# The hand-over from attention to experts: earlier counts, a tile table over partitions, 20 idle products in place of 60

## The edit

Four things move. In the last group the two counts go from steps 5 and 15 to steps 2 and 12, and the logits, exponentials and turns that feed them go one to three steps earlier. The table of tiles, before 72 values along each partition's row, is laid over the partitions, one tile each, and the number of tiles of an expert is made by a shift in place of 26 comparisons; the wide comparison that `last_kept` also needs moves behind the maxima. SyncE reads the places of chunk 1 after the rows of chunk 0 have been sent for, not before. The idle products go from 60, 4 and 10 to 20, 2 and 8.

```diff
-        "last": ["", "", "", "l", "", "c", "", "", "", "", "l", "", "", "", "", "c", ""],
+        "last": ["", "", "c", "l", "", "", "", "", "l", "", "", "", "c", "", "", "", ""],
...
-        "last": {1: "X2", 3: "post", 8: "X3"},
+        "last": {1: "X2", 3: "post", 7: "X3"},
...
-                    e = sp.value_load(tile_at[0:1, 1, t:t + 1], min_val=0, max_val=E - 1)
+                    e = sp.value_load(tile_at[t:t + 1, 1:2], min_val=0, max_val=E - 1)
...
-            ahead = [row_places(0)]
+            ahead = row_places(0)
             load_weights(0)
-            ahead.append(row_places(1))
             for q in range(KT):
                 sp.wait_ge(put_done[q], 16 * QN * B)
-            for k in range(2):
-                load_rows(k, ahead[k])
+            load_rows(0, ahead)
+            load_rows(1, row_places(1))
             load_weights(1)
...
-            keep_busy(60)
+            keep_busy(20)
             pe.wait_ge(ends_own, 1)
...
-            keep_busy(4)
+            keep_busy(2)
             pe.wait_ge(ends_max, 1)
...
-            keep_busy(10)
+            keep_busy(8)
             turn_in(0)
...
-                    if kind == "last" and j in (2, 12):
-                        exp_piece((2, 12).index(j))
+                    if kind == "last" and j in (1, 10):
+                        exp_piece((1, 10).index(j))
...
                     if j == 5:
                         ln_mean(im, 1, 3)
                         ln_centre(im, 1, 3)
-                    if j == 6:
                         ln_squares(im, 1, 3)
                         ln_var(im, 1, 3)
-                    if j == 7:
+                    if j == 6:
                         for part in range(4):
...
-                    if kind == "last" and j == 11:
+                    if kind == "last" and j == 9:
                         dve.wait_ge(a_used, base + 3 * ONE)
                         choose_piece(1)
...
                 dve.tensor_reduce(end_max[:], ps_m[0:E, 0:P], AX.X, ALU.max).then_inc(ends_max, 1)
+                order.then(dve.tensor_tensor(less, tiles_at[:].unsqueeze(2).to_broadcast([P, TILES, E]),
+                                             needs[:, 1, :].unsqueeze(1).to_broadcast([P, TILES, E]), ALU.is_ge))
                 dve.wait_ge(ends_full, 1)
...
-                order.then(dve.tensor_tensor(cmp, total[:].unsqueeze(2).to_broadcast([P, E, ROUNDS]),
-                                             steps[:].unsqueeze(1).to_broadcast([P, E, ROUNDS]), ALU.is_gt))
-                order.then(dve.tensor_reduce(needs[:, 0, :], cmp, AX.X, ALU.add))
+                order.then(dve.tensor_scalar(needs_i[:], total[:], float(TILE - 1), None, ALU.add))
+                order.then(dve.tensor_scalar(needs_i[:], needs_i[:], TILE.bit_length() - 1, None, ALU.arith_shift_right))
+                order.then(dve.tensor_copy(needs[:, 0, :], needs_i[:]))
                 square = less[:, 0:E, :]
                 order.then(dve.tensor_tensor(square, upto[:], needs[:, 0, :].unsqueeze(1).to_broadcast([P, E, E]), ALU.mult))
                 order.then(dve.tensor_reduce(needs[:, 1, :], square, AX.X, ALU.add))
-                order.then(dve.tensor_tensor(less, tiles_at[:].unsqueeze(2).to_broadcast([P, TILES, E]), each(needs[:, 1, :]), ALU.is_ge))
-                order.then(dve.tensor_reduce(tile_t[:, 0, :], less, AX.X, ALU.add))
-                order.did(dve.tensor_scalar(tile_at[:, 1, :], tile_t[:, 0, :], float(E - 1), None, ALU.min))
-                order.then(dve.tensor_tensor(less2, less, each(needs[:, 0, :]), ALU.mult))
-                order.then(dve.tensor_reduce(tile_t[:, 1, :], less2, AX.X, ALU.add))
-                order.then(dve.scalar_tensor_tensor(out=tile_t[:, 1, :], in0=tile_t[:, 1, :], scalar=-1.0, in1=tiles_at[:], op0=ALU.mult, op1=ALU.add))
+                order.then(dve.tensor_scalar(has[:, 0, :], needs[:, 1, :], tile_no[:, 0:1], None, ALU.is_le))
+                order.then(dve.tensor_tensor(has[:, 1, :], has[:, 0, :], needs[:, 0, :], ALU.mult))
+                order.then(dve.tensor_reduce(tile_t[:], has[:], AX.X, ALU.add))
+                order.did(dve.tensor_scalar(tile_at[:, 1:2], tile_t[:, 0:1], float(E - 1), None, ALU.min))
+                order.then(dve.scalar_tensor_tensor(out=tile_t[:, 1:2], in0=tile_t[:, 1:2], scalar=-1.0, in1=tile_no[:], op0=ALU.mult, op1=ALU.add))
```

More of the change, by code:

```diff
@@ L188, in tower @@
         e_base = sb("e_base", [P, E])
-        steps = sb("steps", [P, ROUNDS])
+        tile_no = sb("tile_no", [P, 1])
+        has = sb("has", [P, 2, E])
+        needs_i = sb("needs_i", [P, E], I32)
         upto = sb("upto", [P, E, E])
@@ L193, in tower @@
         needs = sb("needs", [P, 2, E])
-        tile_t = sb("tile_t", [P, 2, TILES])
-        tile_at = sb("tile_at", [P, 2, TILES], I32)
+        tile_t = sb("tile_t", [P, 2])
+        tile_at = sb("tile_at", [P, 2], I32)
         ident2 = sb("ident2", [P, D])
@@ L264, in tower @@
         less = free[:, 448:448 + TILES * E].rearrange("p (t e) -> p t e", e=E)
-        less2 = xs32[:, 512:512 + TILES * E].rearrange("p (t e) -> p t e", e=E)
         xmT = xs32[:, 512:1536].rearrange("p (c s) -> p c s", c=2)
@@ L498, in load_weights @@
                 for t in (2 * k, 2 * k + 1):
-                    e = sp.value_load(tile_at[0:1, 1, t:t + 1], min_val=0, max_val=E - 1)
+                    e = sp.value_load(tile_at[t:t + 1, 1:2], min_val=0, max_val=E - 1)
                     sp.dma_start(wx[:, t % (2 * XR), :], experts[bass.ds(e, 1)].rearrange("a p w -> (a p) w")).then_inc(w_in[k % XR], 16)
             def row_places(k):
-                return [sp.value_load(tile_at[0:1, 0, t:t + 1], min_val=0, max_val=SLOTS) for t in (2 * k, 2 * k + 1)]
+                return [sp.value_load(tile_at[t:t + 1, 0:1], min_val=0, max_val=SLOTS) for t in (2 * k, 2 * k + 1)]
             def load_rows(k, places):
@@ L545, in _ @@
                       allow_small_or_imprecise_dtypes=True).then_inc(made, 1)
-            pool.iota(steps[:], pattern=[[TILE, ROUNDS]], base=0, channel_multiplier=0,
+            pool.iota(tile_no[:], pattern=[[0, 1]], base=0, channel_multiplier=1,
                       allow_small_or_imprecise_dtypes=True)
@@ L1780, in tiles @@
             def tiles():
-                def each(v):
-                    return v.unsqueeze(1).to_broadcast([P, TILES, E])
-                cmp = less[:, 0:ROUNDS, :].rearrange("p j e -> p e j")
-                order.then(dve.tensor_tensor(cmp, total[:].unsqueeze(2).to_broadcast([P, E, ROUNDS]),
-                                             steps[:].unsqueeze(1).to_broadcast([P, E, ROUNDS]), ALU.is_gt))
-                order.then(dve.tensor_reduce(needs[:, 0, :], cmp, AX.X, ALU.add))
+                order.then(dve.tensor_scalar(needs_i[:], total[:], float(TILE - 1), None, ALU.add))
+                order.then(dve.tensor_scalar(needs_i[:], needs_i[:], TILE.bit_length() - 1, None, ALU.arith_shift_right))
+                order.then(dve.tensor_copy(needs[:, 0, :], needs_i[:]))
                 square = less[:, 0:E, :]
@@ L1792, in tiles @@
                 order.then(dve.tensor_reduce(needs[:, 1, :], square, AX.X, ALU.add))
-                order.then(dve.tensor_tensor(less, tiles_at[:].unsqueeze(2).to_broadcast([P, TILES, E]), each(needs[:, 1, :]), ALU.is_ge))
-                order.then(dve.tensor_reduce(tile_t[:, 0, :], less, AX.X, ALU.add))
-                order.did(dve.tensor_scalar(tile_at[:, 1, :], tile_t[:, 0, :], float(E - 1), None, ALU.min))
-                order.then(dve.tensor_tensor(less2, less, each(needs[:, 0, :]), ALU.mult))
-                order.then(dve.tensor_reduce(tile_t[:, 1, :], less2, AX.X, ALU.add))
-                order.then(dve.scalar_tensor_tensor(out=tile_t[:, 1, :], in0=tile_t[:, 1, :], scalar=-1.0, in1=tiles_at[:], op0=ALU.mult, op1=ALU.add))
-                order.then(dve.scalar_tensor_tensor(out=tile_t[:, 0, :], in0=tile_t[:, 0, :], scalar=float(ROUNDS), in1=tile_t[:, 1, :], op0=ALU.mult, op1=ALU.add))
-                order.then(dve.tensor_scalar(tile_at[:, 0, :], tile_t[:, 0, :], float(TILE), float(SLOTS), ALU.mult, ALU.min))
+                order.then(dve.tensor_scalar(has[:, 0, :], needs[:, 1, :], tile_no[:, 0:1], None, ALU.is_le))
[3 more added lines that the diff above has]
+                order.then(dve.scalar_tensor_tensor(out=tile_t[:, 1:2], in0=tile_t[:, 1:2], scalar=-1.0, in1=tile_no[:], op0=ALU.mult, op1=ALU.add))
+                order.then(dve.scalar_tensor_tensor(out=tile_t[:, 0:1], in0=tile_t[:, 0:1], scalar=float(ROUNDS), in1=tile_t[:, 1:2], op0=ALU.mult, op1=ALU.add))
+                order.then(dve.tensor_scalar(tile_at[:, 0:1], tile_t[:, 0:1], float(TILE), float(SLOTS), ALU.mult, ALU.min))
                 dve.sem_inc(table_ready, 1)
```

## The program it belongs to

```python
h = tok(x)                                  # (4, 4096, 64)
h = h + attn(layernorm(h))                  # full attention, one head of 64
x = layernorm(h).reshape(T, D)              # T = 16384
idx = argmax(softmax(x @ gate_w + gate_b))  # one of 8 experts
pos = (cumsum(one_hot, axis=0) * one_hot).sum(-1) - 1
kept = pos < C                              # C = 1.25 * T / 8
buf = zeros(E, C, D).at[idx, pos].set(x)    # tokens sorted by expert
ybuf = relu(buf @ w1 + b1) @ w2 + b2
out = h + ybuf[idx, pos] * (prob * kept)
```

## Baseline

| stretch, us | TensorE busy | VectorE busy | GpSimd busy (instructions) | granted TensorE clock |
|---|---|---|---|---|
| 1366 to 1404, last group | 35.63 of 38 | 16.61 | 15.89 (16) | 1.00 |
| 1404 to 1412 | 6.60 of 8 | 3.89 | 4.28 (5) | 1.00 |
| 1412 to 1420 | 3.82 of 8 | 4.69 | 6.08 (7) | 0.77 |
| 1420 to 1435 | 15.00 of 15 | 7.91 | 6.49 (6) | 0.90 |
| 1435 to 1450 | 14.04 of 15 | 7.08 | 0.00 (0) | 1.00 |
| 1460 to 1640, experts | 130.25 of 180 | 116.86 | 137.36 (135) | 0.92 |

### Its profile

One profiled execution on the slowest core, in us unless ns is written; L12 is line 12 of the kernel. 1 busy time (PEld: TensorE's weight loads), 2 busy tenths in 40 slices (PEclk: granted clock), 3 DMA queues, 4 the chain that ended last, 5 costly groups with the idle time before them and its releaser, 6 DMA issues. The chain is left out here.

```text
span 1643.6 us, 24850 instructions
## 1 busy us (share of the span) xinstructions
PE 1506.9 (92%) x9011; PEld 734.8 (45%) x9011; DVE 1194.8 (73%) x1949; ACT 696.2 (42%) x838; POOL 484.0 (29%) x447
## 2 busy tenths in 40 slices
PE   4569999999999999999999999999999999899881
PEld 2234444445444444454444444544444444676551
DVE  4867788886877888867878888677566775477662
ACT  1124444444444444444444444445444444154440
POOL 4702222101003445010034450101600002557776
PEclk9759999999999999999999999999999999999996
DMA  8910000200000002000000000000000000244440
GB/s 339 407 39 1 1 1 1 53 1 1 27 2 11 11 11 74 1 1 11 17 8 8 7 15 1 1 4 27 24 1 1 1 1 17 91 133 132 131 120 1
DMA packets 36564, 71.16 MB, mean 43 GB/s; under 512 B 9545, under 2 KB 28390, under 8 KB 31580
## 3 DMA queue, kind: packets, MB, share of 16 engines
q1 hardware_dynamic: 27568, 59.83, 11.2%
q0 software_dynamic: 8640, 9.74, 1.9%
q10 hardware_dynamic: 236, 0.01, 0.0%
HBM read 27.81 MB, written 45.19 MB: 44 GB/s over the span
## 5 line engine op out<-in xcount | busy, mean ns | idle before, releaser
L1099 ACT ACTIVATE p<-ps_sa 128x1024 f32<-128x1024 f32 x512 | 524.4, 1024 | 655.3 <-PE ps_sa L898 652.7
L1370 DVE TENSOR_REDUCE mx<-ps_sa 128x2 f32<-128x1024 f32 x512 | 621.5, 1223 | 239.3 <-PE ps_sa L685 223.3
L815 PE MATMUL ps_o<-p,xn 128*64 128x512 f32 x2048 | 555.3, 621 | 0.2
L890 PE MATMUL ps_sa<-q,xT 64*128 64x512 f32 x1024 | 253.2, 491 | 8.7 <-ACT p L1099 6.6
L556 POOL DMA_INDIRECT slots_x<-xw,put_at x128 | 130.7, 1021 | 394.4 <-DVE put_at L1749 200.9
L685 PE MATMUL ps_sa<-xT,q 64*128 64x512 f32 x1024 | 215.6, 417 | 14.9 <-DVE mx L1370 12.1
L890 PEld LDWEIGHTS ps_sa<-q,xT 64*128 64x128 f32 x1024 | 96.0, 184 | 281.4 <-ACT p L1099 249.3
L898 PE MATMUL ps_sa<-q,xT 64*128 64x512 f32 x1024 | 206.5, 399 | 0.0
L892 PE MATMUL ps_sa<-q,xT 64*128 64x512 f32 x1024 | 203.8, 394 | 0.0
L815 PEld LDWEIGHTS ps_o<-p,xn 128*64 128x64 f32 x2048 | 101.8, 135 | 184.3 <-issue 177.0
L633 POOL DMA_INDIRECT out<-p,add_at x142 | 145.0, 1021 | 65.5 <-issue 41.2
(11 more groups left out here) (256 smaller groups left out, 1372.7 us busy)
## 6 DMA issues: line engine op xcount, KB each, us to landing
slots_x<-xw SPq DMA_DIRECT2D x26, 1040.0 KB, 22.9
h<-in_experts SPq DMA_DIRECT2D x72, 130.0 KB
xm<-slots_x SPq DMA_DIRECT2D x72, 130.0 KB
xh<-in_x SPq DMA_DIRECT2D x8, 528.0 KB, 7.3
xc<-in_x SPq DMA_DIRECT2D x8, 512.0 KB, 9.2
out<-h SPq DMA_DIRECT2D x4, 1024.0 KB, 3.9
out<-p,add_at POOLq DMA_INDIRECT x142
slots_x<-xw,put_at POOLq DMA_INDIRECT x128, 2.3
```

Of the source, the lines that this page charges most:

```text
L815: mm = pe.matmul(ps_o[D * i:D * (i + 1), :], xn[:, t // G % 2, 2 * j + i, :], p32[:, j % R32, i * 512:(i + 1) * 512], start=(j == 0), stop ...
L890: pe.matmul(ps_s[:, 2 * (j % SB) + half, :], xT[rows, x, 0, keys], q1[rows, t % 3, :], start=True, stop=False)
L1099: act.activation(p32[:, j % R32, :], ps_s[:, 2 * (j % SB):2 * (j % SB) + 2, :], ACT.Exp, scale=SCALE).then_inc(p_ready, 1)
L1370: dve.tensor_reduce(mx[:, a % QT, 2 * (a // QT):2 * (a // QT) + 2], a_pair(base + p), AX.X, ALU.max).then_inc(a_used, 2)
```

## On the chip

Run time went down by 0.6%.

The changed kernel took 1631.33 us (median of 6 runs, 1629.09 to 1634.91) against 1642.15 us (median of 6) before: a ratio of 0.994, 95% interval 0.9927 to 0.9952, that is 7.9 to 12.0 us less. The predicted 1634.5 us is 3.2 us too high; the range, 1631 to 1638.5, holds the time by 0.33 us.

What follows compares the result with a forecast made beforehand. Packed GpSimd scatters end the kernel, following TensorE's first turn, held by idle products. From 1642.15 us, the turn 8 us earlier, against perhaps 0.4 us lost in the last group, led to 1634.5 us; 8 in 10 between 1631 and 1638.5.

Steps and rivals of the forecast that it cites:

- the idle products ended last: Between attention and experts: TensorE's 120 idle passes, 15.14 us from 1419.97, held the first turn; removing 44 products saves about 11 us.
- the end follows the first scatter: GpSimd from 1450.51 us: scatters packed, 137.36 us busy in 180 us, so the end moves with the first scatter.
- what the rows waited for: First expert rows: last puts end near 1426.4 us, then landing and loading; turn at about 1431.2 us, 8 us earlier.
- the last four puts of tokens: GpSimd before the experts: with earlier counts these start near 1420.7 and end near 1426.4 us.
- 2.3 us for the landing: After the last put ends near 1426.4 us, its data takes 2.3 us to land before the rows load.
- about 2.5 us to load the rows: After the last put has landed, loading the rows takes about 2.5 us, an estimate, before TensorE's turn.
- The empty queue: GpSimd: both earlier counts moved some 6 us forward leave its queue empty, so the last puts start near 1420.7 us.
- the row maxima: VectorE after the table: table about 2.6 us in place of 5.7 us, so maxima come at about 1425.6 us.
- free of idle products: TensorE before the first turn: with its remaining 10 idle products it is free by about 1429.5 us.
- The clock: First chunk of experts: fewer idle products may leave it at the lower clock, giving back 2 to 5 us.
- The last group: Last attention group: moving the counts inside it costs perhaps 0.4 us.

## Looking back

### Why the prediction was right

**The main cause: the idle products ended last.** The kernel went from 1642.15 to 1631.33 us. Between attention and experts TensorE multiplies an identity with itself, 60 + 4 + 10 products before and 20 + 2 + 8 after the change. The forecast said that TensorE's own 60 idle products held back the first turn of expert rows, not the data. That is shown from both sides. With 20, 2 and 8 idle products put alone into the old kernel, the way from ScalarE's last copy of the attention's output to the first turn (the hand-over) fell from 33.24 to 28.40 us, so 4.84 of the change's 9.43 us. With 60, 4 and 10 put back into the changed kernel it was 33.35 us: the earlier counts, the smaller table and SyncE's new order together bring nothing while TensorE multiplies an identity.

**The other half needs all the rest.** Once the idle products are short, the turn waits for the rows of the first chunk, and SyncE sends for these at the end of two chains that run side by side. One goes from VectorE's table of tiles over SyncE's reads of places and experts and its sends for weights; the other over GpSimd's last puts of tokens, up to the landing of the last. Undone one at a time in the changed kernel, the smaller table cost 3.18 us of hand-over, SyncE's new order 1.25 us, the earlier counts 1.89 us. Such costs don't add up. In steps: with the idle products alone the hand-over took 28.40 us, with the table and SyncE's order beside them (the changed kernel with the counts put back) 25.70 us, with all four 23.81 us. So of the 4.59 us that the idle products alone didn't bring, the table and the order bring 2.70 us, until the puts end last, and the earlier counts the other 1.89 us.

**Right: the end follows the first scatter.** The forecast took GpSimd's scatters of results for packed, one straight behind the other, so that the end moves with the first of them. From the first scatter to the end it took 193.09 us before and 192.90 after, and from the turn to the first scatter 11.32 and 11.33 us. What the hand-over gained arrived at the end. That none of it was lost there is in part unexplained: behind the first four scatters GpSimd was not packed (last section).

**Wrong: what the rows waited for.** The forecast let the last four puts of tokens end 20.45 us after the last copy, added 2.3 us for the landing and about 2.5 us to load the rows, and so had the rows sent for at 22.75 us and the turn at 25.25 us. They were sent for at 21.04 us, and the turn came at 23.81 us. The step that failed is that sum, in three places.

- The puts were forecast to start 14.75 us after the copy; they started at 14.10 and ended at 18.93, because their places were ready 0.47 us earlier and each put went 1.28 us after the other, where the forecast had taken the 1.3 to 1.7 us of the old trace. The empty queue is not what made them quicker: with the counts put back, where they again stand behind the second piece, they also go 1.28 to 1.30 us apart. Why the old ones were slower stays open.
- The landing was added to the end of the last put. The trace counts it from the put's start: with the counts put back the last put starts at 1426.11 us, takes 0.98 us on GpSimd and has landed after 2.45 us. By that row the last put of the changed kernel landed about 20.40 us after the copy (an estimate), 0.6 us before the rows were sent for.
- So the puts were no longer the last; SyncE's own instructions were. The forecast didn't have them in its sum at all, though the old trace shows them: 25.75 - 20.13 = 5.6 us from table to rows, and no wait of SyncE for a put. In the changed kernel it is 4.49 us.

With the counts put back to steps 5 and 15 SyncE does wait for the puts, 1.1 us, and sends for the rows 1.9 us later: the mechanism is real, but after the change it was not what ended last. The other terms held: the row maxima came 19.17 us after the copy where 19.65 were forecast, and TensorE was free of idle products at 23.09 us where 23.55 were.

On that landing: the Trainium skill, in "DMA: Bandwidth & Descriptors", section "Anatomy of one DMA — SWDGE (gpsimd) path", fits such a DMA by about 2.0 us and its bytes at 436 GB/s, "Fixed: setup + completion handling" being nearly all of it; for one put of 128 rows of 520 bytes that is an estimate of 2.15 us. The chain with the counts put back shows 2.45 us for one, from its start, so the trace agrees roughly.

**The clock: a risk that the first chunk escaped.** The forecast named 2 to 5 us that a first chunk at the lower clock might give back; they stand in its range and not in its sum. Its reading that the old kernel had the full clock only after 1435 us was too coarse: the 0.90 of 1420 to 1435 us is a mean of 0.50 up to 1422, 0.72 up to 1424 and 1.00 from there. After the change the first chunk lost nothing: 11.33 against 11.32 us from turn to scatter. The clock was low where TensorE had had little to do, and the 20 idle products lie on that stretch:

```profile
1404.00:1412.00 8.00, 3.55 (x28) 3.11 (x26) 4.79 (x25) 2.10 (x4) 4.17 (x5) 0.83 0.43 162
1412.00:1420.00 8.00, 8.00 (x52) 7.62 (x52) 5.65 (x27) 0.00 (x0) 3.91 (x4) 0.75 0.14 41
1420.00:1426.00 6.00, 4.43 (x44) 3.77 (x42) 2.44 (x6) 0.60 (x1) 0.00 (x0) 1.00 0.53 147
1426.00:1432.00 6.00, 4.46 (x43) 3.08 (x40) 2.97 (x9) 3.12 (x7) 0.00 (x0) 1.00 0.45 114
1432.00:1440.00 8.00, 7.72 (x66) 5.41 (x68) 4.19 (x14) 2.96 (x7) 3.91 (x4) 0.79 0.47 125
```

These are windows of the changed kernel (window, its length, busy time and instructions of PE, PEld, DVE, ACT and POOL, granted clock, DMA). From 1404 to 1412 us TensorE was busy 3.55 us of 8. In shorter windows, from 1412 to 1416 us the clock was 0.50, the level of 1.2 GHz, while TensorE was busy throughout, and it was 1.00, the level of 2.4 GHz, from 1418 us, before the turn at 1423.17. The Trainium skill, in "TensorE: Matmul & The Clock Gate", Part 1, says it so: "the default state is throttled, and activity releases the throttle"; the trace agrees, with 1.00 behind 8.00 us of 8 busy. The dip to 0.79 came behind the first chunk, after TensorE had waited 1.71 us for the next rows. With the counts put back it did come to the first chunk: TensorE waited 2.10 us for the rows, the clock fell to 0.52, and turn to scatter took 12.59 us, 1.26 us longer. So the earlier counts are worth 1.89 us at the turn and 3.15 us at the first scatter. That the remaining 20 idle products are needed for this wasn't tried.

**The last group** was forecast to lose 0.4 us by the moved counts. From its first to its last exponential it lost 0.33 us, but behind it 0.70 us came back: 4.26 us before and 3.56 us after from the last exponential to the copy. In the old chain of waits the second count stood ahead of the last products there, for 0.54 us. So the forecast erred twice to the same side, 8.0 us for the hand-over where 9.43 were gained and 0.4 us lost in the last group where 0.37 were gained, and its time came out too high.

### What to carry to other kernels

Products that only keep TensorE busy get onto the path as soon as what TensorE waits for comes earlier than they end: size them by the wait that they cover, and again after each change that shortens it. When several chains meet at one point, undo the parts one at a time in the changed kernel and put the main one alone into the old: here only the part that ended last showed a gain alone, and the gains of the others existed only behind it. Count the issuing engine's reads and sends as work: here two reads moved behind the sends for the first rows were worth 1.25 us. And count a DMA's landing from the point that the trace counts it from.

### What the runs showed that was not expected

SyncE's instructions are slow enough to set the pace of the experts' start. In the changed kernel a read of a place followed the one before by 0.56 us (1421.29 to 1421.85) and a send by 0.52 us (1422.57 to 1423.09), and GpSimd waited 2.51 us ahead of its fifth scatter, the first of the second chunk: ahead of that chunk's last products TensorE had waited 1.71 us for the rows of the third, and then ran at the lower clock (1.92 and 1.82 us for two groups of products that took 1.03 and 1.14 us in the next round). Yet from the first scatter to the end the time was not longer, 192.90 against 193.09 us: the 142 scatters were 142.6 us busy against 145.0 us. Why they ran a little faster stays open. With the idle products alone and with SyncE's old order GpSimd waited as long there (2.91 and 2.50 us), and that stretch took 193.94 and 193.99 us; over all seven traces it lies between 192.87 and 193.99 us.
